# An audio tower with gathered rows: the first tile's row list handed over early in every batch, and the drain's TensorE waits filled with unread products

## The diff under test

- In batches 1 to 15, TensorE turns tile 0's list as soon as tile 0's picks are done, between the second and the third pair of heads (`early_tensor`), into bank 5, and waits for VectorE's copy. VectorE waits for that turn after tile 0's picks and copies 57 columns; tile 1's part follows at the end, as before.
- The keys of the picks have their bit fields the other way round, which takes one VectorE operation less for each tile; the capacity step (`cap_vector`) uses accumulating operations in place of four reductions a batch.
- `late_tensor` adds unread products of 128x484 to TensorE's waits in turns 17 and 18: before the sums, between the steps of the heads and before the steps of the back.
- In turn 17 the output product of the heads is accumulated pair by pair; 2 of its 8 pieces are left for the end.
- In turns 17 and 18 TensorE first waits for the dense part of the last batch to be kept.

```diff
+LATE = {1: 6, 2: 1, 4: 6, 6: 3, 7: 1, 9: 8, 11: 1, 14: 16, 15: 1, 16: 3}
...
-        self.back, self.of, self.warm = k >= 3, k - 3, 1 <= k < B
+        self.back, self.of, self.warm, self.late = k >= 3, k - 3, 1 <= k < B, k > B
...
+        def late_tensor(pe, seen, n):
+            for _ in range(n if seen.late else 0):
+                nc.tensor.matmul(ps[4][:, 0:2 * T], half_of("sel"), half_of("sel", 0, 2 * T), start=True, stop=True)
...
                 nc.vector.tensor_copy(idxf[:, t], idxF[:]).then_inc(s_pk_idx, 1)
+                if b and t == 0:
+                    dve.wait_ge(s_pk_idxT, seen(s_pk_idxT))
+                    nc.vector.tensor_copy(idxT[b % 2][PICKS:128, P - CHUNK:FETCHES], ps[5][PICKS:128, P:T])
+                    nc.vector.tensor_copy(idxT[b % 2][:, 0:P - CHUNK], ps[5][:, CHUNK:P]).then_inc(s_idx_ready, 1)
...
             if b:
-                dve.wait_ge(s_pk_idxT, seen(s_pk_idxT, 2))
-                nc.vector.tensor_copy(idxT[b % 2][:], ps[2][:, CHUNK:T]).then_inc(s_idx_ready, 2)
+                dve.wait_ge(s_pk_idxT, seen(s_pk_idxT))
+                nc.vector.tensor_copy(idxT[b % 2][0:PICKS, P - CHUNK:FETCHES], ps[2][0:PICKS, P:T]).then_inc(s_idx_ready, 1)
...
-            nc.vector.tensor_scalar(kbits[:, 1], bits, 127, 15, ALU.bitwise_and, ALU.logical_shift_left)\
-                .then_inc(s_dve, seen.one())
...
+                    late_tensor(pe, seen, 18 if u < UNITS - 1 else 3)
                     pe.wait_ge(fetched[(b * UNITS + u) % SLOTS], landed(b * UNITS + u))
...
-            nc.vector.tensor_tensor(b_sm[:, 1], b_sm[:, 0], own, ALU.mult).then_inc(s_dve, seen.one())
-            dve.wait_ge(s_dve, seen.steps)
-            nc.vector.tensor_reduce(cnt[:, t:t + 1], b_sm[:, 1], AX.X, ALU.add).then_inc(s_dve, seen.one())
+            nc.vector.scalar_tensor_tensor(b_sm[:, 1], b_sm[:, 0], 1.0, own, ALU.mult, ALU.mult, accum_out=cnt[:, t:t + 1])\
+                .then_inc(s_dve, seen.one())
...
                 dense_tensor(pe, seen, b + 1, range(8 * n, 8 * n + 2))
+                if n == 2 and seen.picks:
+                    early_tensor(pe, seen, b + 2)
                 if seen.heads:
+                    late_tensor(pe, seen, 3)
                     pe.wait_ge(s_m_copied, seen(s_m_copied))
...
+                    if n and seen.late:
+                        joined_tensor(n - 1)
+                    late_tensor(pe, seen, 13)
                     pe.wait_ge(s_m_norm, seen(s_m_norm))
...
+                    late_tensor(pe, seen, 3)
                     pe.wait_ge(s_m_pTc, seen(s_m_pTc))
...
-                for t in range(2):
-                    for p in range(H2 // 2):
-                        last = nc.tensor.matmul(ps[5][0:P, C * t:C * t + C], outT[:, p, tile(t)],
-                                                V("l2f_o")[:, C * p:C * p + C], start=p == 0, stop=p == H2 // 2 - 1)
+                for n in range(3 if seen.late else 0, 4):
+                    last = joined_tensor(n)
                 last.then_inc(s_m_out, 1)
...
+        def early_tensor(pe, seen, b):
+            pe.wait_ge(s_pk_idx, seen(s_pk_idx))
+            pe.wait_ge(s_d_masked, (b - 1) * TILES + 18)
+            ends_tensor(ps[5], idxf[:, 0], pads[0])
+            nc.tensor.transpose(ps[5][0:PICKS, tile(0)], idxf[:, 0], K("ident")[:, 0:P]).then_inc(s_pk_idxT, 1)
+            pe.wait_ge(s_idx_ready, 2 * b + 1)
...
         def turned_tensor(pe, seen, b):
-            for t in range(2):
+            for t in range(1 if b else 0, 2):
...
             if not seen.back or slot is None:
                 return
+            late_tensor(pe, seen, LATE.get(slot, 0))
...
+                        if k > B:
+                            pe.wait_ge(s_d_kept, B)
```

## The computation

```python
def _L2_ffn_ref(x, Wq_pk, pk_keys, Wq, keys_table, values_table, Wo):
    # HEADS = 8, NUM_KEYS = 64, NUM_KV = 4096, PK_TOPK = FINAL_TOPK = 16
    def _pk(x, Wq_pk, pk_keys):
        q = (x @ Wq_pk).reshape(b, n, P, HEADS, DIM_KEY).transpose(2, 0, 1, 3, 4)
        sim = jnp.einsum('pbnhd,pkhd->pbnhk', q, pk_keys)
        scores, idx = jax.lax.top_k(sim, PK_TOPK)
        ...
        final_scores, pk_idx = jax.lax.top_k(score, FINAL_TOPK)
        final_indices = jnp.take_along_axis(index, pk_idx, axis=-1)
        return (jax.nn.softmax(final_scores, axis=-1), final_indices)
    ...
    k = jnp.einsum('bnhk,bnhkd->bnhd', kv_scores, keys_table[ind])
    v = jnp.einsum('bnhk,bnhkd->bnhd', kv_scores, values_table[ind])
    sim = jnp.einsum('bihd,bjhd->bhij', q, k)
    ...                                    # causal mask, softmax over j
    out = jnp.einsum('bhij,bjhd->bhid', attn, v)
    return out.transpose(0, 2, 1, 3).reshape(b, n, HEADS * DIM) @ Wo

def _L3_ffn_ref(x, attention_mask, wr, br, w1, b1, w2, b2):
    weights = (jnp.einsum('bsd,do->bso', x, wr) + br)[..., 0]
    _, idx = jax.lax.top_k(weights, k)     # the tokens with the largest weights pass
    ...
    h = jax.nn.gelu(jnp.einsum('bkd,dh->bkh', sel, w1) + b1)
    y = (jnp.einsum('bkh,hd->bkd', h, w2) + b2) * w_sel[..., None]
    return jnp.zeros_like(x).at[batch_idx, sel_idx].set(y) + x
```

## The kernel as it stood

| what | us |
|---|---|
| median of three runs | 3876.56 |
| the profiled execution's own time | 3866.71 |
| its span | 3864.9 |
| mean granted clock of TensorE over the span | 0.897 of full speed |
| busy: TensorE, VectorE, ScalarE, GpSimd | 3114.9, 2672.6, 1369.0, 2730.6 |
| first and last gather start | 167.8 and 3780.0 |
| the copy of the list into `idxT` (L783) starts, batches 1, 2, 3, 7 and 15 | 404.0, 630.9, 852.7, 1740.3, 3539.2 |
| the last turn's capacity step: four reductions (L1424, L1432), each | 0.40 to 0.41 |

### One profiled run, no edit

One profiled execution on the slowest core, in us unless ns is written; L12 is line 12 of the kernel. 1 busy time (PEld: TensorE's weight loads), 2 busy tenths in 40 slices (PEclk: granted clock), 3 DMA queues, 4 the chain that ended last, 5 costly groups with the idle time before them and its releaser, 6 DMA issues.

```text
span 3864.9 us, 61530 instructions
## 1 busy us (share of the span) xinstructions
PE 3114.9 (81%) x20324; PEld 1878.1 (49%) x20324; DVE 2672.6 (69%) x12887; ACT 1369.0 (35%) x3570; POOL 2730.6 (71%) x2852
## 2 busy tenths in 40 slices
PE   7377888888888888888788888888888888887844
PEld 4134445454545545464554536455454645545533
DVE  4767757786877768686776768677676867767322
ACT  2123234333424333343434334343433434343413
POOL 0177677777777777777777777777777777777770
PEclk9689889898999989999998999989999989998855
DMA  3023233232323323242332324232232423223320
GB/s 87 13 60 102 69 82 95 61 111 60 109 70 91 88 69 104 61 118 61 93 85 74 105 54 119 60 95 84 75 104 54 118 60 97 74 74 97 107 54 9
DMA packets 139974, 309.16 MB, mean 80 GB/s; under 512 B 54700, under 2 KB 56748, under 8 KB 139270
## 3 DMA queue, kind: packets, MB, share of 16 engines
q0 software_dynamic: 91136, 186.83, 18.5%
q1 hardware_dynamic: 48518, 118.40, 9.9%
HBM read 304.04 MB, written 0.99 MB: 79 GB/s over the span
## 4 chain that ended last, share of the span: by engine, by line
POOL 60%; issue 20%; PE 9%; DVE 9%; ACT 2%; DMA 0%; SPq 0%; POOLq 0%; DVEq 0%; ACTq 0%
POOL rowbuf L1203 60%; PE psum L435 2%; DVE lw L637 1%; DVE kvn L643 1%; PE psum L1230 1%; DVE cr L896 0%; PE psum L1536 0%; DVE lw L839 0%; DVE i L835 0%; DVE qT L1269 0%; PE psum L1162 0%; DVE i L849 0%; DVE kT L1269 0%; PE psum L482 0%; PE psum L1507 0%
## 5 line engine op out<-in xcount | busy, mean ns | idle before, releaser
L1203 POOL DMA_INDIRECT rowbuf<-table,idxT x2848 | 2730.4, 959 | 1050.1 <-issue 866.4
L435 PE MATMUL psum<-half_sb 128*128 128x484 f16 x2494 | 672.5, 391 | 33.4 <-ACT pr L1033 25.0
L1526 PE MATMUL psum<-ranks,half_sb 128*128 128x512 f16 x512 | 204.4, 399 | 239.1 <-DVE qT L1269 117.0
L435 PEld LDWEIGHTS psum<-half_sb 128*128 128x128 f16 x2494 | 227.0, 102 | 318.0 <-issue 123.9
L1269 DVE SCALAR_TENSOR_TENSOR qT<-psum,actT 128x512 f32<-128x512 f32 x256 | 174.3, 681 | 196.0 <-ACT actT L1045 195.7
L1536 PE MATMUL psum<-qT,ring 128*128 128x242 f32 x1024 | 266.6, 385 | 0.0
L1536 PE MATMUL psum<-kT,ring 128*128 128x242 f32 x1024 | 262.0, 379 | 0.0
L1526 PEld LDWEIGHTS psum<-ranks,half_sb 128*128 128x128 f16 x512 | 49.5, 97 | 422.4 <-DVE qT L1269 241.2
L1045 ACT ACTIVATE sm<-psum 128x512 f32<-128x512 f32 x256 | 153.5, 600 | 265.1 <-PE psum L1522 265.1
L1230 PE MATMUL psum<-rowbuf,wmain 128*32 128x128 f32 x4608 | 187.6, 313 | 57.7 <-DMA rowbuf<-table,idxT 57.7
L1521 PE MATMUL psum<-score_hi,half_sb 128*128 128x512 f16 x512 | 201.2, 393 | 30.4 <-ACT actT L1045 29.8
(11 more groups left out here) (388 smaller groups left out, 6387.8 us busy)
## 6 DMA issues: line engine op xcount, KB each, us to landing
ring<-blocks SPq DMA_DIRECT2D x256, 384.0 KB
rowbuf<-table,idxT POOLq DMA_INDIRECT x2848
xwin<-x SPq DMA_DIRECT2D x32, 272.2 KB
xT_sb<-xT SPq DMA_DIRECT2D x32, 62.5 KB
const_sb<-const SPq DMA_DIRECT2D x1, 1227.0 KB
half_sb<-half SPq DMA_DIRECT2D x1, 1182.0 KB, 23.3
rowbuf<-lattice SPq DMA_DIRECT2D x1, 1024.0 KB, 15.7
out<-h SPq DMA_DIRECT2D x16, 60.5 KB
```

The costliest lines, as they stand in the source:

```text
L435: nc.tensor.matmul(ps[bank][:, 0:DENSE * T], half_of("sel"), half_of("sel", 0, DENSE * T), start=True, stop=True)
L1203: pool.indirect_dma_start(rowbuf[:, n % SLOTS, i], None, table, bass.IndirectOffsetOnAxis(ap=idxT[b % 2][:, at:at + 1], axis=0))\
L1526: nc.tensor.matmul(ps[5][:, 0:COLS], half_of("sel", 128 * j), ranks[:], start=True, stop=True)\
```

## Measured

The edit saved 0.81% of the run time.

The changed kernel took 3844.74 us, the median of 5 runs (3835.82 to 3848.81), against 3876.56 us before (3870.14 to 3881.11, 5 runs): ratio 0.9919, 95% interval 0.9904 to 0.9934. The medians are 31.8 us apart. The profiled executions are only 21.7 us apart (spans of 3864.9 and 3843.2 us): the one of before took 3866.71 us and was faster than all five timed ones. What a trace shows in one place is therefore compared with other traces, and totals with medians.

A forecast was written before the change was run, and what follows sets the result against it. GpSimd's gathers set the pace up to the last gather, then a serial tail follows. Terms 15.7 - 2 + 15 + 1.5 + 1.5 = 31.7 us off 3876.6 give about 3845 us, range 3833 to 3860.

The forecast's parts named there:

- the terms for the tail: Serial tail after the last gather: 15 us from a higher TensorE clock, 1.5 from the split output product, 1.5 from fewer reductions.
- GpSimd sets the pace up to its last gather: From first list to last gather: GpSimd's 178 gathers a batch, about 1.25 us apart, set the pace; a serial tail follows.
- 15.7 us of waits go: Second and third batches: tile 0's list, ready some 45 us sooner, removes GpSimd's two later list waits, together 15.7 us.
- Some of it comes back as waits for buffers, 2 us: GpSimd, running further ahead, may meet a gather buffer not yet summed once or twice; 2 us given back.
- The round trip between VectorE and TensorE, put at 2 to 3 us a batch, stays hidden: Each batch's early hand-over costs a 2 to 3 us round trip, partly paid by dropped operations; the front keeps up.
- The dearer case: Round trip lengthens the front beyond 225 us, say 229; buffers free late every batch; about 3900 us; slower given 0.04.
- The 221.9 us between lists: Third to seventh list: lists came 221.9 us apart against 225 us for the gathers, so the front keeps up.
- The tail gets 15 us shorter by the clock: Tail: unread products lift TensorE's clock from 0.50 to near 0.9; 43.35 us busy shrinks to about 24; 15 us counted.
- The output product in parts and the shorter capacity step, 1.5 us each: End of tail: splitting the 3.52 us product takes up to 3 us, four 0.41 us reductions leave; 1.5 us counted each.

## Review

### Why the prediction was right

The forecast was 3845 us, in a range from 3833 to 3860 us; the kernel took 3844.74 us, against 3876.56 us before. **The gain has two causes of about equal size, which add up.** The early hand-over of tile 0's list takes away the one or two times that GpSimd, which sets the pace, waited for a list: alone it makes the kernel before 14.2 us faster (3863.43 against 3877.68 us), and taking it out of the changed kernel costs 16.8 us. The unread products raise TensorE's clock in the serial tail, from the last gather to the end: alone they make the kernel before 15.9 us faster (3861.8 us), and taking them out costs 8.7 us by the medians and 12.0 us in the tail. The two alone make 30.1 us together, where the whole change measured 31.8 us. These medians are only good to several microseconds (8.7 and 15.9 us are two measures of the same products), so the sizes are taken from the traces: 15.7 us of waits, and 12.0 to 12.7 us of the tail.

That the number came within 0.3 us is luck. Five runs of the changed kernel spread over 13 us, and the terms for the tail, 18 us in the forecast, measured 15.3 us (84.9 against 69.6 us).

- **GpSimd sets the pace up to its last gather.** Held. In each of the six traces its busy time, its issue gaps of 0.3 us and its waits make up the time up to the last gather. An earlier list is therefore worth what GpSimd waited for it, and no more. The lists of 15 batches come earlier, and only the one or two that had been late paid.
- **15.7 us of waits go.** Held: with the hand-over they were 0, 0 and 0.3 us in three traces, without it 15.7, 15.2 and 21.4 us. The forecast took one trace's number for a fixed one, and it varies from run to run.
- **Some of it comes back as waits for buffers, 2 us.** Held: 2.8 us in the changed kernel, where 0.6 us stood before. TensorE had not yet summed a unit of the batch before, and one gather waited 2.5 us for it. It is no fixed price: the changed kernel without the unread products had 3.1 us, and the kernel before with the hand-over alone 0.6 us.
- **The round trip between VectorE and TensorE, put at 2 to 3 us a batch, stays hidden.** It stayed hidden, and its size was smaller. In the second batch VectorE's casts of tile 0's and of tile 1's picks start 39.1 us apart before, 40.1 us in the changed kernel and 40.5 us in the kernel before with the hand-over alone, so it costs 1.0 to 1.4 us there. The dearer case, in which the front falls behind the gathers in every batch (3900 us), did not come: the buffer waits were two in the whole changed kernel. (The 221.9 us between lists that the forecast set against 225 us for the gathers are the mean from the copy at 852.7 to that at 1740.3 us, the fourth to the eighth list.)
- **The tail gets 15 us shorter by the clock.** Right in its mechanism, too large in size: 12.0 us (81.6 against 69.6 us, with the output product in parts and the shorter capacity step in both) and 12.7 us (84.9 against 72.2 us, without them). A second trace with all of these edits and the unread products, in which the lists are handed over at the end, had a tail of 68.1 us, so a tail of the same work differs by 1.5 us between traces. The granted clock went from 0.50, the level of 1.2 GHz, to 0.86 to 0.89 as a mean over the tail. At the higher level the transposes of a pair took 0.89 in place of 1.58 us, and a whole pair 10.02 in place of 12.96 us. The term was sized by TensorE's busy time, 43.35 us, at a clock near 0.9, less 4 us for overlap and overrun. But the first pair after the last gather still ran about half at the lower level and took 12.09 us, and there three unread products took 1.39 us in a wait that had been 0.80 us. The clock fell twice more: to 0.58 from 3816 to 3820 us, after a stretch of 4 us with TensorE busy for 2.77 us, where six unread products took 2.55 in place of 1.39 us and overran their wait, and to 0.51 in the last 6 us.
- **The output product in parts and the shorter capacity step, 1.5 us each.** Together right: 3.3 us in the tail with the clock at its lower level (84.9 against 81.6 us) and 2.6 or 4.1 us with the higher one (72.2 against 69.6 and 68.1 us). The split was different. The product's end went from 3.52 us (16 products) to 1.08 us (4 products), 2.4 us; the rest is 0.9 us, and it is saved behind TensorE's last product, where the last part of the capacity step stands.

The Trainium skill, page "TensorE: Matmul & The Clock Gate", part 1, "What's actually happening", says that a hardware block gates the array's clock by how busy TensorE has lately been, and that the granted rate has two levels. The traces agree: without the unread products TensorE was busy for 43.20 of 81 us in the tail and the granted clock was 0.50 throughout; with them it was busy for 53.92 of 70 us and the clock was 0.86, a mean of stretches at 1.00 and of others near 0.50.

**Left open.** GpSimd's busy time for the same 2848 gathers was 2729.9 to 2741.9 us in the six traces, with a median of 0.94 us for one gather in all of them. That some are longer in one run than in the next is seen; what lengthens them was not tried. The traces do show where the longest ones stand. Of the 52 to 78 gathers of a trace that took over 1.2 us, 34 to 46 run beside the two VectorE operations that write `prT` from `pr` (128x512, f16), and only 103 to 114 of all 2848 gathers do. So it is in the kernel before, for a gather of 1.31 us and VectorE's operations beside it:

```profile
1971.35 1.31 POOL L1203 DMA_INDIRECT rowbuf<-table,idxT  x1 [0.30 <-issue]
```
```profile
1971.08 0.75 DVE L1304 SCALAR_TENSOR_TENSOR prT<-pr,const_sb 128x512 f16<-128x512 f16 x1 [0.34 <-ACT pr L1033]
1971.75 0.41 DVE L1301 TENSOR_SCALAR prT<-pr,const_sb 128x512 f16<-128x512 f16 x1
```

That the one lengthens the other is not shown: no run moved these operations. In the two profiled executions the difference of the busy times hides a part of the gain: of the 15.7 us that were saved in list waits, 6.2 us were lost to a busy time that was larger in the trace of the changed kernel, and 2.2 us went to buffer waits. The small edits (the keys with one operation less, the shorter capacity step, the output product in parts) were never tried by themselves, and the medians do not give one size for them: beside the hand-over alone they make the kernel 10.0 us faster (3853.41 against 3863.43 us), beside the unread products alone 0.2 us (3861.56 against 3861.8 us). In the tails they are worth 2.6 to 4.1 us; whether they save anything before the tail is open.

### What to carry to other kernels

When one engine sets the pace, price an earlier hand-over by that engine's waits in its own row of the profile, not by how much earlier the data come: here tile 0's list came 40 to 47 us before the rest of its batch's, in fifteen batches, and only the two late ones paid. A serial tail at the lower clock is worth filling with unread products, if each group fits into its wait at the higher clock. Here 12.0 of TensorE's 43.2 us came back, not the half that the ratio of the two levels would give: the first steps still ran at the lower level, the clock fell twice more, and products that overran their wait took some of the gain back. Take such a change apart with each half alone and each half left out, and read the stage of each in the trace: 12 us are hard to see in a total of 3850 us and easy in a tail of 85 us.

### What the runs showed of the hardware

The granted clock in the first batches differs from run to run of nearly the same instructions, and how late the second batch's list is goes with it. Windows of TensorE in the kernel before (busy time, granted clock, DMA share, GB/s):

```profile
250.00:290.00 40.00, 31.16 (x179) 0.93 0.20 53
290.00:330.00 40.00, 32.39 (x160) 0.96 0.23 63
```

and in the kernel before with the unread products in its drain, which is the same program up to there:

```profile
250.00:290.00 40.00, 32.10 (x150) 0.80 0.19 53
290.00:330.00 40.00, 36.02 (x169) 0.78 0.19 53
```

With the clock at 0.93 and 0.96 the second list was copied at 404.0 us and GpSimd waited 12.6 us for it; at 0.80 and 0.78 it was copied at 413.1 us and GpSimd waited 21.4 us. In the changed kernel the clock was 0.80 and 0.86 in these stretches and the last part of the list was copied at 412.9 us, and GpSimd waited for none of it. The other three traces fall in line: 402.1 us at 0.96 and 0.96 (the kernel before with the hand-over alone), 406.7 us at 0.90 and 0.91 (the changed kernel with the lists at the end) and 412.8 us at 0.81 and 0.79 (the changed kernel without the unread products). So the early hand-over also takes this spread out of GpSimd's waits. That the clock makes the list late was read from six traces and not tried by itself.
